# Five additions and copies of 512 columns on GpSimd, issued as four pieces of 128 columns each

## The edit

Each of the five operations becomes a loop over the four tiles, at the same place in GpSimd's order. Each piece signals its semaphore, so a waiter's value is multiplied by `T`; all waiters still wait for all four pieces. For `xo` the wait for the last tile of `xB_part` becomes a wait for each tile in turn. The order of all engines and all other instructions stay.

```diff
-                    sp.wait_ge(sig("xb_ready"), i)
+                    sp.wait_ge(sig("xb_ready"), i * T)
...
-                pool.tensor_tensor(xb[:, :, :], xin[:, :, :], b2m[:, :].unsqueeze(1).broadcast_to([P, T, D]),
-                                   ALU.add).then_inc(sig("xb_ready"), 1)
+                for t in range(T):
+                    pool.tensor_tensor(xb[:, t, :], xin[:, t, :], b2m[:, :], ALU.add).then_inc(sig("xb_ready"), 1)
...
-                pool.tensor_tensor(xb[:, :, :], xA[:, :, :], fb2[:, :].unsqueeze(1).broadcast_to([P, T, D]),
-                                   ALU.add).then_inc(sig("xb2_ready"), 1)
+                for t in range(T):
+                    pool.tensor_tensor(xb[:, t, :], xA[:, t, :], fb2[:, :], ALU.add).then_inc(sig("xb2_ready"), 1)
...
-                pool.wait_ge(sig("xB_part"), i * 4 + 4)
-                pool.tensor_tensor(xo[:, :, :], xB[:, :, :], ob[:, :].unsqueeze(1).broadcast_to([P, T, D]),
-                                   ALU.add).then_inc(sig("xo_ready"), 1)
+                for t in range(T):
+                    pool.wait_ge(sig("xB_part"), i * T + t + 1)
+                    pool.tensor_tensor(xo[:, t, :], xB[:, t, :], ob[:, :], ALU.add).then_inc(sig("xo_ready"), 1)
...
-                pool.tensor_tensor(ctxTB[:, :, :], ctxT[:, :, :], ones[:, :].unsqueeze(1).broadcast_to([P, T, P]),
-                                   ALU.mult).then_inc(sig("ctxTB_ready"), 1)
+                for t in range(T):
+                    pool.tensor_tensor(ctxTB[:, t, :], ctxT[:, t, :], ones[:, :], ALU.mult).then_inc(sig("ctxTB_ready"), 1)
...
-                pool.tensor_tensor(acc[:, :, :], xC[:, :, :], bh[:, :, :], ALU.add).then_inc(sig("xh_ready"), 1)
+                for t in range(T):
+                    pool.tensor_tensor(acc[:, t, :], xC[:, t, :], bh[:, t, :], ALU.add).then_inc(sig("xh_ready"), 1)
...
-                v.wait_ge(sig("xo_ready"), i + 1)
+                v.wait_ge(sig("xo_ready"), i * T + T)
...
-                        v.wait_ge(sig("xh_ready"), i + 1)
+                        v.wait_ge(sig("xh_ready"), i * T + T)
...
-                pe.wait_ge(sig("ctxTB_ready"), i + 1)
+                pe.wait_ge(sig("ctxTB_ready"), i * T + T)
```

More of the change, by code:

```diff
@@ L870, in chain_a @@
                 yield "A14"
-                v.wait_ge(sig("xb_ready"), i + 1)
+                v.wait_ge(sig("xb_ready"), i * T + T)
                 v.tensor_tensor(xb[:, :, :], xb[:, :, :], x1[:, :, :], ALU.add).then_inc(sig("xb_sum"), 1)
@@ L1012, in chain_a @@
                 v.wait_ge(sig("q_small"), i * 10 + 10)
-                v.wait_ge(sig("xb2_ready"), i + 1)
+                v.wait_ge(sig("xb2_ready"), i * T + T)
                 if not first(i):
-                    v.wait_ge(sig("xo_ready"), i)
+                    v.wait_ge(sig("xo_ready"), i * T)
                     v.wait_ge(sig("fh_ready"), i * 4)
@@ L1101, in chain_c @@
                 yield "C1"
-                v.wait_ge(sig("xo_ready"), i + 1)
+                v.wait_ge(sig("xo_ready"), i * T + T)
                 if not first(i):
-                    v.wait_ge(sig("xh_ready"), i)
+                    v.wait_ge(sig("xh_ready"), i * T)
                 v.wait_ge(sig("o_ps"), i * 2 + 1)
@@ L1318, in chain_a @@
                 if not first(i):
-                    act.wait_ge(sig("ctxTB_ready"), i)
+                    act.wait_ge(sig("ctxTB_ready"), i * T)
                 copy(ctxT[:, :, :].rearrange("p t s -> p (t s)"), PA[:, 1, :], "ctx_ps", i + 1, "ctxT_ready")
```

## The program it belongs to

```python
x = x + mamba2_block(layernorm(x))            # L0 attn: scan, gate, then an MLP whose bias is b2m
x = x + pointer_attention(layernorm(x), ctx)  # L0 xattn: a window of three context rows
x = x + bitlinear_ffn(layernorm(x))           # L0 ffn: quantised, second bias fb2
x = x + conv_attention(layernorm(x))          # L1 attn: attention twice, output bias ob
x = x + cross_attention(layernorm(x), ctx)    # L1 xattn: 16 heads over ctx
x = x + moe(layernorm(x))                     # L1 ffn: y = h + sum over 8 experts, h the norm itself
```

## Where the time went without the edit

| | |
|---|---|
| Time, median of 3 runs | 2551.92 us (2549.22 to 2552.06) |
| Profiled execution | 2550.84 us, span 2549.0 us |
| PE busy | 2156.9 us, 85% of the span |
| DVE busy | 1903.6 us, 75% |
| ACT busy | 1149.2 us, 45% |
| POOL (GpSimd) busy | 422.9 us, 17%, 708 instructions |
| Chain that ended last | PE 53%, DVE 28%, ACT 10%, issue 6%, POOL 2% |
| The five operations, 16 times each | xo 22.6, ctxTB 21.9, xb 20.4 and 20.3, acc 20.2 us |

### Profiler output for the unedited kernel

One profiled execution on the slowest core, in us unless ns is written; L12 is line 12 of the kernel. 1 busy time (PEld: TensorE's weight loads), 2 busy tenths in 40 slices (PEclk: granted clock), 3 DMA queues, 4 the chain that ended last, 5 costly groups with the idle time before them and its releaser, 6 DMA issues.

```text
span 2549.0 us, 70959 instructions
## 1 busy us (share of the span) xinstructions
PE 2156.9 (85%) x30410; PEld 1603.0 (63%) x30410; DVE 1903.6 (75%) x6077; ACT 1149.2 (45%) x2019; POOL 422.9 (17%) x708
## 2 busy tenths in 40 slices
PE   3467898889989898898989888998989889897867
PEld 2344666666666676666767666666767666675655
DVE  5455778787887888787787878788787878886444
ACT  2143545545454544545454544535454454544221
POOL 3121112111121212112111211112121211210000
PEclk7677799998989999898999989899998989998877
DMA  4000000000000000000000000000000000000000
GB/s 111 7 5 8 2 14 6 14 6 8 8 6 14 6 15 6 14 7 2 14 6 14 6 14 6 8 8 6 15 6 14 6 11 7 5 4 6 4 6 5
DMA packets 64042, 27.34 MB, mean 11 GB/s; under 512 B 32600, under 2 KB 62624, under 8 KB 63728
## 3 DMA queue, kind: packets, MB, share of 16 engines
q1 hardware_dynamic: 61568, 22.35, 3.5%
q10 hardware_dynamic: 2160, 0.45, 0.1%
HBM read 18.60 MB, written 4.19 MB: 9 GB/s over the span
## 4 chain that ended last, share of the span: by engine, by line
PE 53%; DVE 28%; ACT 10%; issue 6%; POOL 2%; SPq 1%; DMA 0%; DVEq 0%; POOLq 0%
PE PC L1907 6%; PE PB L1774 4%; PE PA L1594 3%; DVE acc L1224 2%; PE PA L1580 2%; PE PA L1599 2%; DVE nmx L1050 2%; PE PB L1741 2%; PE PB L1719 2%; PE PB L1731 2%; ACT room_keys L1265 2%; PE PB L1710 2%; PE PC L1879 2%; DVE st L741 2%; PE PC L1880 1%
## 5 line engine op out<-in xcount | busy, mean ns | idle before, releaser
L1907 PE MATMUL PC<-mw,room_hidden 128*128 128x128 f32 x2048 | 259.3, 280 | 2.0 <-DVE acc L1224 2.0
L1907 PEld LDWEIGHTS PC<-mw,room_hidden 128*128 128x128 f32 x2048 | 241.5, 192 | 13.1 <-issue 5.0
L537 POOL TENSOR_TENSOR rs<-var,mhalf 128x8 f32<-128x8 f32 (+1 forms) x64 | 75.6, 1181 | 910.5 <-DVE var L774 372.6
L1050 DVE TENSOR_REDUCE nmx<-PB 128x16 f32<-128x1024 f32 x128 | 156.0, 1219 | 60.9 <-PE PB L1719 60.9
L1377 ACT ACTIVATE room_turn<-PB 128x512 f32<-128x512 f32 x256 | 138.9, 594 | 106.9 <-PE PB L1741 106.3
L1224 DVE SCALAR_TENSOR_TENSOR acc<-PC,cwt,acc 128x128 f32<-128x128 f32 x512 | 143.7, 343 | 52.8 <-PE PC L1907 52.3
L1774 PE MATMUL PB<-Vx,room_turn 128*64 128x54 f32 x4096 | 158.8, 235 | 25.2 <-ACT room_turn L1377 25.2
L1774 PEld LDWEIGHTS PB<-Vx,room_turn 128*64 128x64 f32 x4096 | 141.3, 147 | 58.9 <-ACT room_turn L1377 35.6
L1434 ACT ACTIVATE room_hidden<-PC,mb 128x512 f32<-128x512 f32 x128 | 87.7, 685 | 135.0 <-PE PC L1881 135.0
L1373 ACT ACTIVATE shift<-PB 16x256 bf16<-16x256 bf16 x128 | 48.0, 375 | 192.2 <-PE PB L1725 191.5
L1255 ACT ACTIVATE room_cturn<-PC 128x512 f32<-128x512 f32 x128 | 69.7, 594 | 114.6 <-PE PC L1847 114.0
(11 more groups left out here) (365 smaller groups left out, 5402.7 us busy)
## 6 DMA issues: line engine op xcount, KB each, us to landing
xin<-in_x_dram SPq DMA_DIRECT2D x16, 256.0 KB, 3.0
ctxn<-in_ctx_dram SPq DMA_DIRECT2D x16, 256.0 KB, 3.1
out_dram<-acc SPq DMA_DIRECT2D x16, 256.0 KB, 2.3
idsb<-in_itok_BxS_dram SPq DMA_DIRECT2D x32, 64.0 KB, 2.7
maskE<-in_mask_Bx1xSxS_ff_dram SPq DMA_DIRECT2D x16, 128.0 KB, 2.3
room_cturn<-in_L_ffn_W_dram SPq DMA_DIRECT2D x1, 1024.0 KB
room_hidden<-in_L_ffn_W_dram SPq DMA_DIRECT2D x2, 256.0 KB
w_in<-in_L_attn_W_in_dram ACTq DMA_DIRECT2D x1, 274.0 KB, 3.4
```

The costliest lines, as they stand in the source:

```text
L537: pool.tensor_tensor(dst, src, mhalf[:, 0:k], ALU.pow).then_inc(sig(done), 1)
L1050: v.tensor_reduce(nmx[:, t % 2, :], PB[:, :, :].rearrange("p k (a s) -> p (k a) s", s=S), AX.X, ALU.max, negate=True).then_inc(sig("shift_ ...
L1907: ins = mm(PC[:, 2, tile(t)], hid[:, e % 2, c_, tile(t)], mw2[:, 2 * e + c_, :], start=(c_ == 0), stop=(c_ == 1))
```

## Measured

New time over old: 0.9856, so faster.

The changed kernel takes 2514.21 us (median, 2512.90 to 2515.26) against 2551.22 us: a ratio of 0.9856, 95% interval 0.9839 to 0.9873. The forecast was 2552.5 us, with 2547.5 to 2558 us as its range.

A forecast was written before the change was run, and what follows sets the result against it. The prediction took PE and DVE, passing each other work, as the bound. It summed 2552 + 0 on the path, with interference of 1 to 3 us left beside it, and forecast 2552.5 us, range 2547.5 to 2558 us.

The forecast's parts named there:

- None of it should reach the end: GpSimd's added 0.35 to 0.7 us per operation: absorbed by idle time behind xb, ctxTB and second xb; path term zero.
- the interference: GpSimd and VectorE running together slow each other; longer GpSimd stretches cost VectorE 1 to 3 us over 16 steps.
- a step as the sum of its work: Over the 16 steps: a zero path term plus some tenths of a microsecond per step of VectorE slowing.
- Four pieces: On GpSimd: about 1.6 us for four, some 0.35 us more than one operation, times 80 some 28 us more.
- the strong rival: On the chain: added GpSimd time holds VectorE for a third of it, about 2561 us; slower by over 0.2%, chance 0.17.

## Looking back

### Why the prediction was wrong

**Main cause.** Two things, each worth about half. GpSimd operations in one piece had held VectorE instructions until they ended, and the pieces hold them for less; and small shifts of VectorE in time moved the steps of the kernel to kinds in which TensorE spends less time at half clock. Before, the steps took 144.3, 146.0 and 146.6 us in turn, at a mean granted clock of 0.95, 0.94 and 0.93; after, nearly all take 143.4 us at 0.95. That is 30.7 of the 36.5 us by which the span fell. Of these, 16 are the excess of the steps of 146.0 and 146.6 us over the kind of 144.3, which is the clock. Of the other 15, some 13 are that a step at 0.95 is 1 us shorter with the same busy time of TensorE (129.6 us): there its length followed VectorE's work, 144.3 us with 117.2 us of it before, 144.1 with 116.8 where 1 us of idle reductions a step was added to the changed kernel, and 143.4 with 115.9 in the changed kernel.

That the clock by itself is enough for the same gain is shown by the kernel with only the two xb and acc in pieces: VectorE did no less work a step than before (117.4 us against 116.8 to 117.2), the two large holds stayed, and it took 2513.6 us, with the steps at 143.4 us, a clock of 0.96 and TensorE busy for 128.4 us. That a mere shift in time moves the clock is shown by the kernel before with one idle VectorE product of 128 columns a step, which delays VectorE by 0.2 us: 2540.2 us, 10 us faster for more work.

**Step that failed: "None of it should reach the end", the term on the path zero.** It was argued from who waits for GpSimd. As to those waits it was right: the idle times behind xb, behind ctxTB and behind the second xb fell from 4.56, 8.99 and 24.18 us to 3.97, 6.63 and 23.76 us, and no new wait for GpSimd appeared. But a GpSimd operation can hold VectorE without any semaphore between them, and such a hold is counted as busy time, not as a wait.

**Step that failed: the interference.** The forecast took from one row (ctxTB 1.38 us against 1.27) that the engines slow each other, priced it at 1 to 3 us, and gave it the sign of the added GpSimd time. It is a hold to the end of the running instruction, and so pieces shorten it. Before, xo held one comparison O so that it took 1.43 us, where a free one takes 0.35 us, and ctxTB held the product rprod so that it took 1.38 us, where a free one takes 0.42 us; in pieces the four O and rprod together take 1.99 us and not 3.62 us. These VectorE rows stood in the trace before, under no name of the diff. Holding xo and ctxTB back whole until VectorE was past them gave 2523.8 us without a piece. Where pieces reach further than the whole operation did, the hold grows: behind acc in pieces the subtraction of shs took 0.38 us and not 0.17 us.

**Step that failed: a step as the sum of its work.** A term of tenths of a microsecond was taken to cost or save as much. It moved whole steps between kinds that lie up to 3.3 us apart (143.24 to 146.57 us, with the same instructions in them). Nor do the gains add up: xo and ctxTB in pieces gave 33 us, the other three 37 us, all five 37 us; acc alone gave 14 us and the two xb alone 16 us, but the three 37 us.

**Terms that were mis-sized.** Four pieces were put at 1.6 us and 28 us in all; they took 1.7 us (xo 2.15), and GpSimd's busy time grew by 36.9 us. None of it showed as a wait. The interference, put at 1 to 3 us slower, came out as some 13 us faster between steps of a like clock, and the clock, for which the sum had no term, as some 16 us faster.

**The other side.** The forecast saw only slower as the strong rival, gave faster by over 0.2% a chance of 0.09, and the lower end of its range was 2547.5 us, 33 us above the measured time. Two things in the profile before spoke for more room: VectorE instructions of one group that differ fourfold in duration, and steps of equal work that differ by 2.3 us with the granted clock.

**What stays open.** Which of the many small shifts bring a cheaper kind of step was not settled. Ahead of a stretch at half clock TensorE's idle gaps were 1.32, 0.74 and 0.52 us, and 0.88, 0.74 and 0.27 us where the clock stayed full; no rule is drawn from that. By which shift of VectorE the two xb in pieces gain 16 us was not found. Nor is it known whether the steps left the kinds of 146.0 and 146.6 us because of the shorter holds at xo and ctxTB or because of the shift at acc and the two xb: the first alone gave 33 us, the second alone 37. That three kernels with different VectorE work came to a mean step of 143.4 us may be chance, as one has less VectorE work and another less time at half clock.

### What to carry to other kernels

Look on VectorE for instructions of one group whose durations differ widely, and see whether a GpSimd instruction ended just when the long one did: a long GpSimd operation can be cut into pieces, or moved to where it holds no VectorE instruction. Here those held were comparisons, products and subtractions with two SBUF inputs, and at least one cast with a single one. In a kernel whose steps repeat, list the length and the granted clock of each step before forecasting: if steps of the same work differ, a change of tenths of a microsecond can be worth microseconds a step in either direction, and the range has to hold that. Don't credit a gain to the part that was changed until that part alone, its complement and a pure delay have been run.

### What the runs showed of the hardware that was not expected

- With work per step that differed by over 1 us on VectorE, three kernels settled at the same step: 143.4 us with all five operations in pieces (115.9 us of VectorE work, clock 0.95), 143.4 us with the two xb and acc (117.4 us, clock 0.96), and 143.4 us as the mean of pairs of 145.3 and 141.4 us with xo and ctxTB held back whole.
- Adding work made a kernel faster: 2540.2 us with an idle product of 0.29 us a step, against 2550.5 us in the same comparison, while a copy that fell into a wait of VectorE changed nothing (2551.7 us).
- A GpSimd addition of 128 columns took 0.46 us and one of 512 columns 1.27 us; four pieces back to back took 1.7 us, a third more than the whole one.
